# Four graph layers in nine stages: all weights as two resident images multiplied once, semaphore-only stage ends with range clears, and joins handed on tile by tile

### Which function is being tuned?

```python
hid = jax.nn.silu(edge_scalars @ fc_w1 * _inv(R))
w = hid @ fc_w2 * _inv(FC_HID)
es = h_s[edge_src]
ev = h_v[edge_src]
m_s1 = w1 * es * e0
m_s2 = w4 * jnp.einsum('eci,ei->ec', ev, e1) * _inv(3)
...
agg_s = jax.ops.segment_sum(mid_s, edge_dst, num_segments=n) * inv_nn
o_s = agg_s @ lin2_ws * a * _inv(S_MID)
```

### What does the change do?

The weights of all stages, with their zeros, are laid out on the host as one image, and their factors as another (each 128 partitions x 3,978 columns of f32). Preparation loads both with two DMAs each (first its own 256 columns, later the other 3,722) and multiplies them once on VectorE; each stage uses a slice of the resident tile. Loads of constants (`scale_col`, `dots`, `sval_t`, `g_col`, `b_col`) are in the image too. The first two steps of each edge stage take their gather indices from the resident index tile. Memsets move from GpSimd to VectorE and shrink, or go. The barriers use semaphores only, the blocks end without GpSimd's drain, and semaphores are cleared by ranges. The join is handed on by tile, in the order 0, 2, 1, 3.

```diff
 def finish_pass(nc, sig):
-    nc.all_engine_barrier()
-    for name, sem in sig.items():
-        if name not in sig.kept:
-            nc.gpsimd.sem_clear(sem)
-    nc.all_engine_barrier()
-def weight_tile(pr, ctx, sig, name, cols, parts):
...
+    nc.all_engine_barrier(sem_only=True)
+    ids = sorted(sem.num for name, sem in sig.items() if name not in sig.kept)
+    first = 0
+    for k in range(1, len(ids) + 1):
+        if k == len(ids) or ids[k] != ids[k - 1] + 1:
+            nc.gpsimd.sem_clear(range(ids[first], ids[k - 1] + 1))
+            first = k
+    nc.all_engine_barrier(sem_only=True)
...
 def prepare(pr):
-        block = ctx.enter_context(nc.Block())
+        own, n_weights = pr.of["p"][1], pr.n_weights
+        w, factors = pr.weights, sb("factors", [P, n_weights])
+        block = ctx.enter_context(nc.Block(no_gpsimd_drain=True))
...
-            w_load(sp)
+            for tile, image in ((w, "weights"), (factors, "factors")):
+                sp.dma_start(tile[:, 0:own], pr.d[image][:, 0:own]).then_inc(sig["own_loaded"], 16)
...
             sp.dma_start(e_0[:, :], pr.d["edge_0"]).then_inc(sig["features"], 16)
+            for tile, image in ((w, "weights"), (factors, "factors")):
+                sp.dma_start(tile[:, own:n_weights], pr.d[image][:, own:n_weights]).then_inc(sig["weights_loaded"], 16)
             sp.wait_ge(sig["mask"], 2)
...
-            w_scale(dve)
+            dve.wait_ge(sig["own_loaded"], 32)
+            dve.tensor_tensor(w[:, 0:own], w[:, 0:own], factors[:, 0:own], ALU.mult).then_inc(sig["own_ready"], 1)
...
             rolled(dve, T, [(out, 0)])
+            dve.wait_ge(sig["weights_loaded"], 32)
+            dve.tensor_tensor(w[:, own:n_weights], w[:, own:n_weights], factors[:, own:n_weights], ALU.mult)
...
     def load_index(self, sp, t, p):
+        if isinstance(t, int) and t < RESIDENT:
+            return
...
     def join(self, pe, space):
         pe.wait_ge(self.sig["firsts_loaded"], 16)
-        for i in range(SUB):
+        for n, i in enumerate(JOIN_ORDER):
+            reach(pe, self.sig["rest_taken"], n - 1)
             for j in range(SUB):
                 mm = pe.matmul(space[0:self.pr.T, i, 0:self.width], self.pr.joins[:, j, i, :], self.firsts[:, j, :],
                                start=j == 0, stop=j == SUB - 1)
-        mm.then_inc(self.sig["rest"], 1)
+            mm.then_inc(self.sig["rest"], 1)
 
     def take_rest(self, act, space):
-        act.wait_ge(self.sig["rest"], 1)
-        act.activation(self.rest[:, :, :], space[0:self.pr.T, :, 0:self.width], ACT.Copy).then_inc(self.sig["rest_taken"], 1)
+        for n, i in enumerate(JOIN_ORDER):
+            act.wait_ge(self.sig["rest"], n + 1)
+            act.activation(self.rest[:, i, :], space[0:self.pr.T, i, 0:self.width], ACT.Copy).then_inc(self.sig["rest_taken"], 1)
 
     def add_rest(self, pool):
-        pool.wait_ge(self.sig["rest_taken"], 1)
-        for j in range(SUB):
+        for n, i in enumerate(JOIN_ORDER):
+            pool.wait_ge(self.sig["rest_taken"], n + 1)
             pool.indirect_dma_start(
...
 def edges_layer3(pr):
         @block.sync
-            w_load(sp)
-            for r, c, n in columns:
-                v = d[f"L3_gnn_{n}"].rearrange("a c -> c a")
-                sp.dma_start(scale_col[r:r + v.shape[0], c:c + 1], v).then_inc(sig["constants"], 16)
-            sp.dma_start(dots[:, :], d["alpha_dot"].to_broadcast([P, NS])).then_inc(sig["constants"], 16)
-            sp.dma_start(sval_t[:, :], d["Ws_val_T"]).then_inc(sig["constants"], 16)
...
+            sp.dma_start(at_ends[:, :], d["dst_ends"].to_broadcast([HEADS, ends * T + 2])).then_inc(sig["ends_loaded"], 16)
```

More of the change, by code:

```diff
@@ L32 @@
 AGG_W = 192
+JOIN_ORDER = (0, 2, 1, 3)
+RESIDENT = 2
 EPS = 1e-5
@@ new lines, in conv_parts @@
+def conv_parts(fc1, fc2, hidden_in, cross, s_parts, v_map, v_factors, n_s):
+    n_w, second = fc2.shape[1], max(32, hidden_in)
+    c_fc1, c_fc2, c_m, end = conv_columns(n_w, n_s)
+    x_col, e_col = n_s, n_s + 96
+    f_s, f_v, f_x = v_factors
+    if cross:
+        v_parts = grouped(c_m + x_col, v_map, f_s, f_v, f_x)
+    else:
+        v = v_map[NS:96, :]
+        v_parts = [(96, c_m + x_col, v, f_v), (0, c_m + x_col + NV, v, f_v), (NV, c_m + x_col + 2 * NV, v, f_v),
+                   (NS, c_m + e_col, v_map[0:NS, :], f_s)]
+    return end, [(0, c_fc1, fc1, hidden_in ** -0.5), (second, c_fc1 + NS, fc1, hidden_in ** -0.5),
+                 (0, c_fc2, fc2, NS ** -0.5), (NS, c_fc2, fc2, NS ** -0.5)] + [
+        (r, c_m + c, m, f) for r, c, m, f in s_parts] + v_parts
@@ new lines, in layer3_columns, with weight_plan @@
+def layer3_columns():
+    n_a = D + HEADS
+    return n_a, 0, 224, 224 + n_a, 352 + n_a, 416 + n_a, 544 + n_a
+def weight_plan(d):
+    r3, r2, ks, kv = 3.0 ** -0.5, 2.0 ** -0.5, NS ** -0.5, NV ** -0.5
+    plan = {}
+    plan["p"] = 2 * P, wide_part(0, d["L0_gnn_lin1_ws"], ks, d["L0_gnn_lin1_wv"], kv) + narrow_blocks(P, d["L0_gnn_lin1_wv"], kv)
+    k_s, k_v, k_m = 0.25 * 96 ** -0.5, 0.25 * 128 ** -0.5, 96 ** -0.5
+    l2s, l2v = d["L0_gnn_lin2_ws"], d["L0_gnn_lin2_wv"]
+    plan["l0"] = conv_parts(d["L0_gnn_fc_w1"], d["L0_gnn_fc_w2"], NS, True, [(0, 0, l2s[0:NS, :], k_s), (NS, 0, l2s[NS:96, :], k_s * r3)],
+                            l2v, (k_v, k_v, k_v * r2), 96)
+    plan["n0"] = D + P, wide_part(0, d["L0_gnn_sc_ws"], ks, d["L0_gnn_sc_wv"], kv) + narrow_blocks(D, d["L0_gnn_sc_wv"], kv)
+    W_vs, f_vs, f_ss, f_sv = d["L1_gnn_W_vs"], r3 * kv * r2, ks * r2, r3 * ks * r2
+    plan["l1"] = 192 + D, [
+        (0, 0, d["L1_gnn_W_ss"], f_ss), (NS, 0, d["L1_gnn_W_vv"], f_vs), (96, NS, W_vs, f_vs), (0, 96, W_vs, f_vs),
+        (NV, 96 + NV, W_vs, f_vs), (NS, 96 + NS, d["L1_gnn_W_sv"], f_sv), (0, 192, d["L1_rad"], 1.0)]
+    plan["n1"] = 3 * D, (full_map(0, d["L1_gnn_L_s"], ks, d["L1_gnn_L_v"], kv) + full_map(D, d["L2_gnn_Wl1_0"], ks, d["L2_gnn_Wl1_1"], kv)
+                         + full_map(2 * D, d["L2_gnn_Wsc0"], ks, d["L2_gnn_Wsc1"], kv))
+    wa, ws, wv = d["L2_gnn_Wa"], d["L2_gnn_Wl2_s"], d["L2_gnn_Wl2_v"]
+    plan["l2"] = conv_parts(d["L2_gnn_Wfc1"], d["L2_gnn_Wfc2"], 16, False, [
+        (0, 0, wa[0:NS, :], k_m), (NS, 0, wa[NS:96, :], k_m * r3), (0, 1, ws[0:NS, :], k_m), (NS, 1, ws[NS:96, :], k_m * r3)],
+        wv, (k_m, k_m, 0.0), NS + 1)
+    column = lambda n: d[f"L3_gnn_{n}"].reshape(-1, 1)
+    maps = []
+    for k, side in enumerate(("src", "dst")):
+        c, ws, wv = D * k, d[f"L3_gnn_Ws_{side}"], d[f"L3_gnn_Wv_{side}"]
+        maps += [(0, c, ws, 1.0), (96, c + NS, wv, 1.0), (NS, c + 96, wv, 1.0), (96, c + P, wv, 1.0)]
+    plan["n2"] = 2 * D + 2 + P, maps + [
+        (0, 2 * D, column("gamma_s"), 1.0), (96, 2 * D, column("gamma_v"), 1.0), (NS, 2 * D + 1, column("gamma_v"), 1.0),
+        (96, 2 * D + 1, column("gamma_v"), 1.0), (0, 2 * D + 2 + NS, column("beta_s"), 1.0)]
+    rbf, alpha, s_val, s_lin = d["L3_gnn_W_rbf"], d["L3_gnn_W_alpha"], d["L3_gnn_Ws_val"], d["L3_gnn_Ws_vlin"]
+    n_a, c_rbf, c_a, c_v, c_hs, c_hv, c_g = layer3_columns()
+    c_d = c_g + NV
+    plan["l3"] = c_d + 3 + NS + 96, [
+        (32, c_rbf, rbf[:, 0:NS], 1.0), (0, c_rbf + NS, rbf[:, NS:128], 1.0), (32, c_rbf + 128, rbf[:, 128:160], 1.0),
+        (0, c_rbf + 160, rbf[:, 160:224], 1.0), (0, c_a, alpha[0:NS, :], 1.0), (NS, c_a, alpha[NS:96, :], r3),
+        (0, c_a + 64, s_val[0:NS, :], 1.0), (NS, c_a + 64, s_val[NS:96, :], r3), (0, c_hs, s_lin[0:NS, :], 1.0),
+        (NS, c_hs, s_lin[NS:96, :], r3), (0, c_g, d["L3_gnn_Wg"], 1.0)] + grouped(c_v, d["L3_gnn_Wv_val"], 1.0, 1.0, r2) + grouped(
+        c_hv, d["L3_gnn_Wv_vlin"], 1.0, 1.0, r2) + [
+        (r, c_d + c, column(n), 1.0) for r, c, n in [(0, 0, "w2_ss"), (NS, 0, "w2_vv0")] + [
+            (r, c, n) for c in (1, 2) for r, n in ((0, "w2_vs"), (NV, "w2_vv1"))] + [
+            (NS, 1, "w2_vs"), (NS + NV, 1, "w2_vv1"), (NS, 2, "w2_sv")]] + [
+        (0, c_d + 3, np.repeat(d["L3_gnn_alpha_dot"].reshape(1, NS), P, 0), 1.0), (0, c_d + 3 + NS, d["Ws_val_T"], 1.0)]
+    plan["n3"] = D, full_map(0, d["L3_gnn_Wps"], 1.0, d["L3_gnn_Wpv"], 1.0)
+    return plan
@@ L376, in gather @@
         reach_gate(pool, sig[self.rows_read], t - 1, sig["pool_gate"])
-        reach_gate(pool, sig[f"index_loaded{p4}"], dma_count(t, p4, 16, 4), sig["pool_gate"])
+        resident = isinstance(t, int) and t < RESIDENT
+        index = self.pr.index[:, t * 3 * SUB:(t + 1) * 3 * SUB] if resident else self.gather_idx[p4]
+        if not resident:
+            reach_gate(pool, sig[f"index_loaded{p4}"], dma_count(t, p4, 16, 4) - (16 if p4 < RESIDENT else 0), sig["pool_gate"])
         for j in reversed(range(SUB)):
@@ L381, in gather @@
                     out=self.rows_in[k][p][:, j, 0:D], out_offset=None, in_=table,
-                    in_offset=bass.IndirectOffsetOnAxis(ap=self.gather_idx[p4][:, slot * SUB + j:slot * SUB + j + 1], axis=0),
```

(121 more changed lines are left out.)

128 lines of the change are left out of this document (33 added, 95 removed).

### What does the profiler show before the change?

How to read it: one execution, slowest core, us unless ns; L and a number is a source line. 1 busy time by engine, 2 the same in 40 slices (tenths; PEclk the granted TensorE clock), 3 DMA queues, 4 the chain that set the end, 5 groups by cost and what they waited for, 6 DMA issues and landing times. The chain is left out here.

```text
span 6852.4 us, 142378 instructions
## 1 busy us (share of the span) xinstructions
PE 5176.7 (76%) x33666; PEld 4717.2 (69%) x33666; DVE 5024.0 (73%) x17401; ACT 3619.9 (53%) x9222; POOL 4012.2 (59%) x4009
## 2 busy tenths in 40 slices
PE   3445999744458887998999566648888888886777
PEld 3334888644447776998777465548888888886777
DVE  2114888689976764776777599968888888886787
ACT  0001555478854445998555389953444444443555
POOL 5765555477756665776666466644444445442776
PEclk6556999955579998999999889977888888887777
DMA  7775555488855554887555489953333333332676
GB/s 134 117 111 132 157 157 158 118 226 234 232 163 150 149 148 131 231 229 201 156 155 160 113 249 268 262 161 76 78 78 78 78 78 78 78 78 61 183 195 183
DMA packets 835187, 1031.91 MB, mean 151 GB/s; under 512 B 239251, under 2 KB 544036, under 8 KB 834990
## 3 DMA queue, kind: packets, MB, share of 16 engines
q1 hardware_dynamic: 637454, 700.88, 36.2%
q0 software_dynamic: 183552, 298.16, 19.7%
q10 hardware_dynamic: 14112, 32.12, 1.6%
HBM read 632.17 MB, written 398.48 MB: 150 GB/s over the span
## 5 line engine op out<-in xcount | busy, mean ns | idle before, releaser
L475 POOL DMA_INDIRECT n_s_rows<-sums,n_s_idx x1568 | 1588.6, 1013 | 670.4 <-issue 444.7
L380 POOL DMA_INDIRECT l_e_g<-table_a,l_e_gidx x1176 | 1165.9, 991 | 1233.3 <-DVE l_rows L1985 601.5
L1893 ACT ACTIVATE l_turned<-l_turn_ps 128x384 f32<-128x384 f32 x784 | 365.3, 489 | 820.8 <-PE l_turn_ps L1793 813.7
L410 ACT ACTIVATE l_e_out<-l_e_sums 128x192 f32<-128x192 f32 (+3 forms) x1568 | 478.5, 311 | 413.3 <-PE l_e_sums L848 148.1
L1793 PE MATMUL l_turn_ps<-ident,l_msg 128*128 128x128 f32 x2352 | 436.7, 317 | 208.8 <-DVE l_msg L2009 202.7
L665 PE MATMUL l_m_ps<-l_w,l_turned 128*128 128x96 f32 (+2 forms) x3920 | 543.6, 270 | 2.7 <-ACT l_turned L713 1.8
L665 PEld LDWEIGHTS l_m_ps<-l_w,l_turned 128*128 128x128 f32 x3920 | 526.3, 192 | 18.0 <-ACT l_turned L713 16.5
L713 ACT ACTIVATE l_turned<-l_turn_ps 128x384 f32<-128x384 f32 (+1 forms) x784 | 335.1, 437 | 371.6 <-PE l_turn_ps L658 366.1
L380 POOL DMA_INDIRECT l_e_g<-table_x,l_e_gidx x392 | 395.0, 1008 | 230.0 <-DMA l_e_gidx<-in_edge_index 123.3
L380 POOL DMA_INDIRECT l_e_g<-table_c,l_e_gidx x392 | 433.0, 1105 | 131.2 <-issue 131.2
L1793 PEld LDWEIGHTS l_turn_ps<-ident,l_msg 128*128 128x128 f32 x2352 | 339.5, 178 | 218.7 <-issue 202.6
(11 more groups left out here) (280 smaller groups left out, 16707.1 us busy)
## 6 DMA issues: line engine op xcount, KB each, us to landing
l_e_drow<-in_dst_rows SPq DMA_DIRECT2D x392, 257.0 KB, 3.8
table_x<-n_x SPq DMA_DIRECT2D x196, 320.0 KB, 4.2
n_x<-table_x SPq DMA_DIRECT2D x196, 320.0 KB, 3.6
table_a<-n_f SPq DMA_DIRECT2D x196, 320.0 KB
sums<-l_e_out SPq DMA_DIRECT2D x98, 384.0 KB
sums<-l_e_out SPq DMA_DIRECT2D x98, 328.0 KB
sums<-l_e_out SPq DMA_DIRECT2D x98, 324.0 KB
table_a<-p_h ACTq DMA_DIRECT2D x98, 320.0 KB
```

Of the source, the lines that this page charges most:

```text
L380: pool.indirect_dma_start(out=self.rows_in[k][p][:, j, 0:D], out_offset=None, in_=table, in_offset=bass.IndirectOffsetOnAxis(ap=self.gathe ...
L410: act.activation(self.out[p][:, j, 0:self.width], self.o_ps[k % 2][:, 0:self.width], ACT.Copy).then_inc(self.sig["out_ready"], 1)
L475: pool.indirect_dma_start(out=self.rows[p][:, j, :], out_offset=None, in_=self.sums, in_offset=bass.IndirectOffsetOnAxis(ap=self.idx[p][:, ...
L1893: act.activation(turned[k % 2][:, :], turn_ps[k % 2][:, 0:3 * P], ACT.Copy).then_inc(sig["turn_taken"], 1)
```

### How fast was the old version?

| | us |
|---|---|
| median of 3 runs | 6823.76 (6815.6 to 6824.22) |
| the profiled execution | 6854.22 |
| its span in the profile | 6852.4 |

### What did the forecast say?

The prediction took the time to be won to lie at nine stage ends, where the pipeline is empty, with steps unchanged. Its terms, 92 + 20 + 5 - 15, gave about 100 us less: 6723 us, range 6700 to 6765.

### Did it help?

Change in run time: -0.31%.

| | us |
|---|---|
| before, median of 11 runs | 6824.89 (6809.37 to 6839.12) |
| after, median of 11 runs | 6807.20 (6796.31 to 6821.55) |
| ratio after / before | 0.9969, 95% interval 0.9957 to 0.9981 |
| profiled execution after | 6809.63, span 6807.8 |

The account below looks back on a forecast made before the run.

Parts of the forecast that it names:

- the steps inside the stages stay as they are: Steps inside all stages: unchanged, as the change acts at nine stage ends, where nearly every microsecond taken comes off the total.
- The openings and semaphore clears: First barrier to first gather, or second barrier at the end: about 110 us in total, about 92 us saved.
- The joins tile by tile and the omitted drains: Four joins: only the last accumulating DMA follows the last matmul, about 5 us each, 20 us; drains perhaps another 5.
- The delay of the preparation: Preparation: 3.8 MB more loaded ahead of mask stores and first x loads, estimated 22 us, 15 of it delaying the stage.
- The strongest way to the other side: 392 edge steps: earlier gathers shift GpSimd, VectorE, DMA-queue phase, 0.4 us longer each, about 6880 us; chance slower 0.04.

### Why was the prediction wrong?

The forecast was 6723 us, in a range of 6700 to 6765, against a measured 6807.20. The direction was right and the size was not. One step of the forecast failed and took 115 us back; the other terms came out some 40 us better than forecast.

**The main cause: the steps of the last edge stage, l3, did not stay as they were.** Their mean went from 17.02 to 18.21 us, 115 us over 97 steps, at a mean granted TensorE clock of 0.74 instead of 0.80. The forecast began with "the steps inside the stages stay as they are", since the change acts where the pipeline is empty. But every step of l3 has a gap of about 2 us in which TensorE waits for VectorE's messages, and the clock falls to its half level just behind it, in the changed kernel in every step, in the kernel before in five of six. Whether it falls and how soon it is back hangs on the fine position of the work. The kernel before repeats a sequence of six steps in 102.40 us, the changed kernel one of eight in 146.78. Two experiments show it. With idle matmuls in TensorE's gap the clock stayed at 1.00, the steps were 15.30 and 15.32 us in both kernels, and the changed one took 6530.86 us against 6671.08: the change was then worth 140 us. With one wait more on ScalarE, which starts one copy of every second step about 0.06 us later, the changed kernel went back to the six-step sequence and took 6685.52 us, 122 less, and below the forecast's range. With l3 alone put back (its own weights, index loads, opening and join, all else changed) the kernel took 6830.93 us with the eight-step sequence still in it, so neither the shared weights nor the short opening make its steps slow.

**The openings and semaphore clears, forecast at 92 us, came at 91.** From the first barrier to the next stage's first gather the four edge stages went from 13.4, 9.2, 12.6 and 26.8 us to 1.2 to 1.5, the four node stages from 9.9, 12.0, 13.2 and 10.8 to 3.1 to 3.4, and the end, from first to second barrier, from 2.3 to 0.5.

**The joins tile by tile and the omitted drains, forecast at 20 and 5 us, came at 32.** From a join's first matmul to the stage's first barrier: 24.2 to 13.9, 21.7 to 12.7, 21.8 to 12.9 and 15.9 to 12.2 us. The stretch in which the drains stood was sized too low: from the last accumulating DMA to the barrier it went from 8.7 to some 3.9 us in the first three edge stages and from 3.8 to 2.8 in l3, some 15 us of the 32 together. With l3's drain and its join in one piece put back it was 3.9 there again; the other three were not tried by themselves.

**The delay of the preparation, forecast at 15 us, was not seen.** TensorE's first matmul came 6.7 us later (46.65 instead of 39.92), yet the stage took 589.5 us against 599.4. The old preparation took 580.0 us in another profile and 599.4 in this one, the new one 586.3 to 593.9 in four, so neither a cost nor a gain can be read from it.

**A term that the forecast didn't have:** the steps of the edge stage l2 went from 6.12 to 5.96 us, some 16 us, and from 6.13 to 5.96 in the pair with the gap in l3 filled; those of l1 stayed at 6.36 and those of l0 went from 7.14 to 7.08. Its cause is open.

**The strongest way to the other side was close to what happened, with another mechanism.** It had the steps grow by a new phase between GpSimd, VectorE and the DMA queues, 0.4 us in each of the 392 edge steps (157 us), with a chance of 0.04. It was 1.19 us in the 98 steps of one stage, the DMA engines were less busy in the stretch that grew (8% against 16%), and what mattered was where TensorE's gap stood against its clock. The rows for it stood in the page: a granted clock at 7 to 8 tenths through nearly all of l3, with TensorE busy for some 8 tenths of it. The clock was up and down there, and this stage's time could move either way with no work changed in it.

What stays open: why ScalarE's copy starts 0.08 us sooner in one of the loop's two code copies. Instructions and operands around it are the same in both kernels. Their place in the program and the numbers of the semaphores are not; neither was tried by itself. It is shown that a wait there brings the six-step sequence back. The start goes with the sequence in four kernels: 0.61 or 0.59 us in one copy with the six steps, 0.53 in both with the eight, though one of the latter two ran ten quick steps first. That this start alone sent the changed kernel into the eight-step sequence is not shown.

### What carries over to other kernels?

Before summing up savings, look at the granted clock of each stage: one that stands between its two levels while TensorE bounds the stage is a stage whose time a change elsewhere can move by per cents, here by 115 us with no work of its steps altered. Close the gap first, as with matmuls nobody reads (154 and 276 us here), and judge other changes on that footing; compare the steps' sequence, not only their mean. The tail of a stage is worth its price too: clearing semaphores as a range, indices kept ready and joins handed on by tile gave some 120 us (91 + 32) over nine stage ends, close to the forecast (92 + 25).

### What did the runs show of the hardware that was not expected?

- TensorE was idle for 1.7 to 2.6 us once a step of 15 to 19 us in l3. In the changed kernel the clock fell to its half level behind every such gap, in the kernel before behind five of six; the mean granted clock was 0.74 and 0.80. With matmuls in the gap it was 1.00.
- Loops of identical work didn't settle to one length of step but to exact repeats, six steps in 102.40 us or eight in 146.78. With l3's own weights, index loads, opening and join put back, the loop ran some ten steps at about 15.3 us, clock 0.94, before it fell into the slow repeat, and it never left that.
- A wait for a semaphore that had long had its value, in every second step, moved a copy by 0.06 us and the kernel by 122 us.
- From the first to the second barrier of a stage end it was 2.1 to 5.2 us with the semaphores cleared one by one and a drain on each engine at the barriers, and 0.4 to 0.8 with range clears and semaphore-only barriers.
